# Window attention: keys and values folded by fp32 matmuls in place of three fp16 terms

**Trace summary.** The page is one execution under the profiler, slowest core; times in us unless marked ns, Lnnn a source line. Parts: engine busy times, 40 slices in busy tenths (PEclk is TensorE's granted clock), DMA queues, the critical chain, the costliest instruction groups (busy, mean ns, idle before and its releaser), DMA issues.

```text
span 639.7 us, 24565 instructions; the slowest of 8 cores (614.2 to 639.7 us)
## 1 busy us (share of the span) xinstructions
PE 429.0 (67%) x10151; PEld 359.1 (56%) x10151; DVE 491.0 (77%) x867; ACT 285.9 (45%) x578; POOL 327.6 (51%) x618
## 2 busy tenths in 40 slices
PE   0000000000589998997989899989899989989985
PEld 0000000000277787786868778877787877878764
DVE  2679988889447886886868789777878977978853
ACT  0000000000157674674746576656656757657641
POOL 6000000000567786676666668684857776867710
PEclk9999999999869997998989899888989999989975
DMA  8999999999136989679595878895969987777563
GB/s 238 341 347 347 328 342 347 347 339 334 49 70 156 236 198 230 179 196 201 162 225 135 216 193 193 220 224 152 210 186 214 205 224 196 220 197 213 150 146 112
DMA packets 81875, 141.03 MB, mean 220 GB/s; under 512 B 9570, under 2 KB 58980, under 8 KB 75620
## 3 DMA queue, kind: packets, MB, share of 16 engines
q1 hardware_dynamic: 80640, 138.45, 78.1%
q10 hardware_dynamic: 1124, 1.01, 0.6%
HBM read 76.50 MB, written 25.17 MB: 159 GB/s over the span
## 4 chain that ended last, share of the span: by engine, by line
PE 57%; issue 7%; POOL 6%; DVE 1%; ACT 1%; POOLq 0%; ACTq 0%; DVEq 0%
PE ps L637 53%; PE ps L740 4%; POOL z_b L305 1%; POOL pooled_b L305 1%; POOL z_a L305 1%; POOL kl_a L336 1%; POOL scores L345 1%; POOL pooled_a L305 1%; DVE x_buf L537 0%; DVE folded_v L508 0%; DVE pl L531 0%; ACT folded_k L595 0%; ACT kv L588 0%; POOL k_b L340 0%; DVE kv L501 0%
## 5 line engine op out<-in xcount | busy, mean ns | idle before, releaser
L595 ACT ACTIVATE folded_k<-ps 128x1024 f32<-128x1024 f32 (+1 forms) x128 | 96.8, 808 | 121.0 <-PE ps L637 121.0
L477 DVE BATCH_NORM_STATS2 stats<-stat_x 128x6 f32<-128x512 f32 x192 | 116.5, 675 | 27.9 <-DMA stat_x<-stat_source 27.8
L581 ACT ACTIVATE kh_a<-pooled_a 128x128 f16<-128x128 f32 x64 | 19.9, 311 | 186.6 <-POOL pooled_b L305 186.4
L637 PE MATMUL ps<-ph,vw 96*128 96x64 f16 (+1 forms) x2048 | 92.9, 199 | 3.0 <-DVE pl L531 1.7
L637 PEld LDWEIGHTS ps<-ph,vw 96*128 96x128 f16 (+1 forms) x2048 | 78.2, 107 | 26.2 <-issue 24.0
L501 DVE SCALAR_TENSOR_TENSOR kv<-ps,kv 128x384 f16<-128x384 f32 x64 | 35.7, 558 | 72.4 <-ACT kv L588 72.4
L508 DVE TENSOR_TENSOR folded_v<-ps,folded_v 128x768 f16<-128x768 f32 (+1 forms) x128 | 87.4, 725 | 4.2 <-ACT folded_v L603 4.0
L637 PE MATMUL ps<-pl,vw 96*128 96x64 f16 (+1 forms) x1024 | 87.0, 198 | 0.0
L603 ACT ACTIVATE folded_v<-ps 128x768 f16<-128x768 f32 (+1 forms) x128 | 76.3, 648 | 14.4 <-PE ps L637 9.7
L349 POOL TENSOR_TENSOR rstd<-spread,power 128x2 f32<-128x2 f32 x1 | 0.7, 720 | 150.7 <-DVE spread L491 150.7
L637 PE MATMUL ps<-part,same_group 128*128 128x1 f32 x2 | 0.6, 363 | 115.1 <-DVE part L440 115.1
(11 more groups left out here) (106 smaller groups left out, 1091.3 us busy)
## 6 DMA issues: line engine op xcount, KB each, us to landing
stat_x<-stat_source SPq DMA_DIRECT2D x48, 1024.0 KB, 21.6
vw<-folded_v SPq DMA_DIRECT2D x384, 96.0 KB, 3.7
x_buf<-x SPq DMA_DIRECT2D x64, 384.0 KB, 5.9
y<-x_buf SPq DMA_DIRECT2D x64, 384.0 KB, 4.5
wkv<-Wkv ACTq DMA_DIRECT2D x1, 384.0 KB, 13.3
wq<-Wqt ACTq DMA_DIRECT2D x1, 256.0 KB, 17.0
wo<-Wo ACTq DMA_DIRECT2D x1, 192.0 KB, 8.7
out_bias<-out_bias_hl ACTq DMA_DIRECT2D x8, 0.4 KB, 6.2
```

The source lines that it names most:

```text
L477: last = nc.vector.bn_stats(stats[span][:, at:at + 6], stat_x[k][:, BN * b:BN * b + BN])
L581: nc.scalar.activation(kh_a[k][:], pooled_a[k][:], ACT.Copy)
L595: last = nc.scalar.activation(to, given, ACT.Copy)
L637: return nc.tensor.matmul(o, left, right, start=start, stop=stop, skip_group_check=True)
```

**Timings so far.**

| what | value |
|---|---|
| time, median of 3 runs | 635.39 us (634.78 to 635.54) |
| the profiled execution | 641.4 us, span 639.7 us (slowest core; the others from 614.2) |
| TensorE (PE) busy, share of the span | 429.0 us, 67%, 10151 matmul records |
| VectorE (DVE) busy | 491.0 us, 77% |
| ScalarE (ACT) busy | 285.9 us, 45% |
| GpSimd (POOL) busy | 327.6 us, 51% |
| chain of waits that ended last | PE 57%, issue 7%, POOL 6% |
| PE busy from 500 to 550 us | 46.16 of 50 us, 1169 records, granted clock 1.00 |
| the low part of keys and values (L501, DVE) | 64 operations of 558 ns |
| folded keys, `ps<-kv,wq` (PE) | 2304 records, 60.9 us |
| folded values, `ps<-wo,kv` (PE) | 1152 records, 46.8 us |

**Reference program.**

```python
v = group_norm(x)                                   # 4 images of 256 x 256 x 192, 32 groups
x_w = windows(roll(v, -4))                          # 8 x 8 tokens per window
x_d = max_pool_2x2(x_w)                             # 16 keys per window
q, k, v = x_w @ Wq + bq, x_d @ Wk + bk, x_d @ Wv + bv      # 6 heads of 32
attn = softmax(mask(q * scale @ k.T + relative_bias))
out = (attn @ v) @ Wo + bo
return x + roll(unwindow(out), 4)
```

**Modification.** Keys and values are moved out of PSUM once, by ScalarE, as fp32 (`kv32`); VectorE's operation for the low part is gone, and TensorE waits for ScalarE (`a_kv`) where it waited for VectorE (`v_kv`). `fold_keys` and `fold_values` do one fp32 matmul per product in place of three fp16 ones, with fp32 weights (`wq32`, `wo32`), so the 36 and 18 matmuls of a step become 12 and 6. The fp16 copies of these two weights are no longer made. The folded values are still split in two fp16 parts, and the attention output is still the sum of three fp16 products. The 9 matmuls ahead of the steps have 384 columns in place of 512.

```diff
-        kv16 = pair("kv16_", [128, 2, KV], F16)
+        kv32 = pair("kv32_", [128, KV])
...
-            def low_keys_values(n):
-                dve.wait_ge(a_kv, n + 1)
-                nc.vector.scalar_tensor_tensor(kv16[n % 2][:, 1], acc(P_K, KV), 1.0 / UP, kv16[n % 2][:, 0],
-                                               ALU.mult, ALU.subtract).then_inc(v_kv, 1)
...
-            def high_keys_values(n):
+            def move_keys_values(n):
                 act.wait_ge(p_kv, n + 1)
                 if n >= 2:
                     act.wait_ge(p_fv, n - 1)
-                nc.scalar.activation(kv16[n % 2][:, 0], acc(P_K, KV), ACT.Copy, scale=1.0 / UP).then_inc(a_kv, 1)
+                nc.scalar.activation(kv32[n % 2][:], acc(P_K, KV), ACT.Copy, scale=1.0 / UP).then_inc(a_kv, 1)
...
             def fold_keys(n):
-                kv = kv16[n % 2]
-                pe.wait_ge(v_kv, n + 1)
+                kv = kv32[n % 2]
+                pe.wait_ge(a_kv, n + 1)
                 if n:
                     pe.wait_ge(v_fv, 2 * n)
                 for turn in TURNS:
                     for part in range(2):
-                        for step, (sw, sk) in enumerate(terms):
-                            for h in turn:
-                                rows = head_rows(h, 0)
-                                slot, at = (0, 0) if h < 4 else (2, 256)
-                                last = mm(acc(key_columns(h) + 128 * part, KEYS),
-                                          wq16[rows, slot + sw, 128 * part:128 * part + 128],
-                                          kv[rows, sk, at:at + KEYS], start=step == 0, stop=step == 2)
+                        for h in turn:
+                            rows = head_rows(h, 0)
+                            chunk, at = (0, 0) if h < 4 else (1, 256)
+                            last = mm(acc(key_columns(h) + 128 * part, KEYS),
+                                      wq32[rows, chunk, 128 * part:128 * part + 128],
+                                      kv[rows, at:at + KEYS], start=True, stop=True)
                 last.then_inc(p_fk, 1)
...
             def fold_values(n):
-                pe.wait_ge(v_kv, n + 1)
+                pe.wait_ge(a_kv, n + 1)
...
                 for turn in TURNS:
-                    for step, (sw, sk) in enumerate(terms):
-                        for h in turn:
-                            rows = head_rows(h, CB)
-                            slot, at = (0, 128) if h < 4 else (2, 256)
-                            last = mm(acc(value_columns(h), C), kv[rows, sk, at:at + KEYS], wo16[rows, slot + sw],
-                                      start=step == 0 and h != BIASED, stop=step == 2)
+                    for h in turn:
+                        rows = head_rows(h, CB)
+                        chunk, at = (0, 128) if h < 4 else (1, 256)
+                        last = mm(acc(value_columns(h), C), kv[rows, at:at + KEYS], wo32[rows, chunk],
+                                  start=h != BIASED, stop=True)
                 last.then_inc(p_fv, 1)
```

More of the change, by code:

```diff
@@ L137, in attention_kernel @@
         wkv32, wkv16 = sb("wkv32", [128, 2, KV]), sb("wkv16", [128, 4, KV], F16)
-        wq32, wq16 = sb("wq32", [128, 2, PX]), sb("wq16", [128, 4, PX], F16)
-        wo32, wo16 = sb("wo32", [128, 2, C]), sb("wo16", [128, 4, C], F16)
+        wq32, wo32 = sb("wq32", [128, 2, PX]), sb("wo32", [128, 2, C])
         value_bias = sb("value_bias", [128, 2])
@@ L189, in attention_kernel @@
         v_half, v_pool = sem("v_half"), sem("v_pool")
-        v_kv, v_fv, v_max, v_sum, v_inv, v_p, v_y = (
-            sem(n) for n in ("v_kv", "v_fv", "v_max", "v_sum", "v_inv", "v_p", "v_y"))
+        v_fv, v_max, v_sum, v_inv, v_p, v_y = (
+            sem(n) for n in ("v_fv", "v_max", "v_sum", "v_inv", "v_p", "v_y"))
         p_kv, p_fk, p_fv, p_s, p_sub, p_t, p_av = (
@@ L405, in constants @@
                 dve.wait_ge(s_weight, 16 * 3)
-                for w32, w16 in ((wo32, wo16), (wkv32, wkv16), (wq32, wq16)):
+                for w32 in (wo32, wkv32, wq32):
                     done(nc.vector.tensor_scalar(w32[:], w32[:], UP, None, ALU.mult))
-                    done(nc.vector.tensor_copy(w16[:, 0:4:2, :], w32[:]))
-                    done(nc.vector.tensor_tensor(w16[:, 1:4:2, :], w32[:], w16[:, 0:4:2, :], ALU.subtract))
+                done(nc.vector.tensor_copy(wkv16[:, 0:4:2, :], wkv32[:]))
+                done(nc.vector.tensor_tensor(wkv16[:, 1:4:2, :], wkv32[:], wkv16[:, 0:4:2, :], ALU.subtract))
                 dve.wait_ge(s_const, 16 * 5)
@@ L548, in _ @@
                     pool_keys(j + 4)
-                if inside(j + 2):
-                    low_keys_values(j + 2)
                 if inside(j):
@@ L627, in _ @@
                 if inside(j + 2):
-                    high_keys_values(j + 2)
+                    move_keys_values(j + 2)
                 if inside(j + 1):
@@ L651, in keys_values @@
                 if n:
-                    pe.wait_ge(v_kv, n)
+                    pe.wait_ge(a_kv, n)
                 if n >= 5:
@@ L667, in keys_values @@
                 last.then_inc(p_kv, 1)
-            terms = ((0, 0), (0, 1), (1, 0))
             def fold_keys(n):
-                kv = kv16[n % 2]
-                pe.wait_ge(v_kv, n + 1)
+                kv = kv32[n % 2]
+                pe.wait_ge(a_kv, n + 1)
                 if n:
@@ L708, in score_bias @@
                     pe.wait_ge(a_exp, n)
-                pe.wait_ge(v_kv, min(n + 2, STEPS))
+                pe.wait_ge(a_kv, min(n + 2, STEPS))
                 o = of_scores()
@@ L776, in _ @@
             for _ in range(WARM):
-                mm(acc(P_X, 512), wq16[:, 0, 0:CA], wq16[:, 0:2].rearrange("p s c -> p (s c)"), True, True)
+                mm(acc(P_X, KV), wkv16[:, 0, 0:CA], wkv16[:, 0], True, True)
             for j in range(-2, STEPS + 3):
```

**After the run.** Run time went down by 1.6%.

| | before | after |
|---|---|---|
| time, median | 635.46 us (634.78 to 637.04, 4 runs) | 624.83 us (624.30 to 627.22, 4 runs) |
| ratio after to before | | 0.9843, 95% interval 0.9811 to 0.9876 |
| profiled execution: time, slowest core's span | 641.4, 639.7 us | 624.55, 622.8 us |
| spans of the 8 cores in it | 614.2 to 639.7 us | 615.3 to 622.8 us |

The kernel became 1.6% faster, where 683 us had been forecast. The profiled execution of before lies 6 us above that kernel's median, so its 17 us of distance from the one of after overstates the gain of 10.6 us.

The account below looks back on a forecast made before the run. The prediction took TensorE to bound the kernel where the change acts. To the old kernel's time, 635.46 us, it added 58 us for longer folds and took off 10 us for fewer stalls: 683 us, range 642 to 700.

Parts of the forecast that it names:

- TensorE bounds the kernel: Where the change acts: TensorE's matmuls and transposes take 6.01 us per step without a wait, plus stalls and lower-clock stretches.
- The freed VectorE is worth little: VectorE loses a 558 ns operation per step, but releases nothing late there, so little is gained.
- TensorE starts in order: Folds on TensorE: the next head overlaps only the second record of a matmul, 2.31 us per step, with tails 2.4.
- the rival forecast: Folds on TensorE: all four heads overlap fully, 1.54 us per step, no more than before; about 645 us.
- the term of 58 us: Folds on TensorE: fp32 costs 0.9 us more per step, 58 us over 64 steps.
- The stalls shrink by 10 us: TensorE's issue stalls, 29.3 us in all, shrink as records per step fall from 158 to 140: 10 us off.
- The sign: Whole kernel: chances of 0.90 for slower, 0.03 for within 0.2% and 0.07 for faster.

**Why the prediction was wrong.**

The forecast was 683 us, 58 us for longer folds less 10 us for fewer stalls; measured were 624.8 us against 635.5, ratio 0.984 (0.981 to 0.988). The main cause of the gain: in the kernel before, TensorE ran its instructions faster than they were brought. It stood still at the ends of blocks of 256 instructions, 0.48 us per step on the mean core, and after the longer of these stalls the clock fell to its lower level, 18 us per core. With fp32 folds a step has 18 records fewer, and its floor, the time of a step that nothing disturbs, is 0.54 us longer; the waits fell to 0.07 us per step and the low clock to 2 us. The 35 us of added TensorE work were more than paid: 35 us added and 10.6 gained make some 45 us that came from the stalls and what hangs on them, where the forecast had taken off 10.

Point by point:

- **TensorE bounds the kernel, with a floor of 6.01 us per step and stalls on top: right.** After, the floor is 6.56 us and in the steps the chain of waits is TensorE's nearly throughout.
- **The freed VectorE is worth little: right.** With VectorE's operation for the low part left out of the old kernel, and its matmuls kept in number, it took 634.8 us against 637.4 (ratio 0.994, 0.989 to 0.998).
- **TensorE starts in order, so that a head overlaps only the second record of the one before it, 2.4 us for both folds: wrong.** The records of the four heads run together. TensorE's records of the keys' fold in the kernel after, counted in slices of 40 ns (us, busy, count, clock, DMA share, GB/s):

```profile
405.90:405.94 0.04, 0.03 (x4) 1.00 0.00 0
...
406.06:406.10 0.04, 0.04 (x4) 1.00 0.00 0
...
406.14:406.18 0.04, 0.04 (x8) 1.00 0.00 0
...
406.26:406.30 0.04, 0.04 (x12) 1.00 0.00 0
```

  Four are on their way first, then eight, then twelve (ends are modelled, so a count holds some that have done). In the trace four records start within 20 ns, the next four 0.21 us later, and from there a round every 0.112 us: which fits the first records of four heads and then their second ones, and not the two of one head after each other. Eight rounds are 0.90 us, which is the 4 x 220 ns of the rival forecast that the heads overlap fully; the fold takes 1.09 us from its start to the next matmul's, because the first round is exposed by 0.1 us and the last by about as much. The weight loads of this fold took 188 ns each in fp32, and 97 ns in fp16 before:

```profile
L629 PEld LDWEIGHTS ps<-kv,wq 32*128 32x128 f32 x1536 | 63.9, 188 | 13.4 <-issue 5.5
...
L637 PEld LDWEIGHTS ps<-kv,wq 32*128 32x128 f16 x2304 | 46.8, 97 | 23.8 <-issue 15.1
```

  The Trainium skill ("TensorE: Matmul & The Clock Gate", Weight-path perf modes) says that the automatic fast weight load does not apply to FP32; the trace fits that, with 188 ns against 97 ns for loads of the same width. The same page (Part 3, The mechanism) says that matmuls start and end strictly in program order, with tiles of different rows 4 ns apart; the fp16 fold of before agrees, with starts 3 to 4 ns apart within a round, and the fp32 starts, 7 ns apart, keep an order too, if the two passes are laid out head after head in each pass.
- **So the term of 58 us was mis-sized.** The forecast had the folds at 2.4 us per step; their rows grew from 1.51 to 2.09 us, and the floor from 6.02 to 6.56 us, 35 us in all. The rival in the forecast, full overlap of four heads, had the mechanism right and put the cost at nothing; the true cost lies between.
- **The stalls shrink by 10 us: the step that failed most.** No row stood behind the 10 us, and the true term is about 45, less the few us that may be VectorE's. The stalls hung on the pace: 0.41 us less per step is 26 us on the mean core, and 16 us less at half clock are worth about 8 more. With three matmuls of no use, 0.64 us, added to each step of the old kernel, which is 41 us, it took 642.9 us against 636.1 (ratio 1.017, 1.007 to 1.028), so 23 to 37 of the 41 us came back with no other change. With 17 matmuls per step cut in two at an unchanged floor, the old kernel took 646.9 us against 637.4, while the new one, cut the same way, took 622.8 against 624.8 uncut and lost nearly all its last stalls. The number of instructions counts through the time that a block of them lasts, though that time alone does not tell how many blocks come late. At 5.20 to 5.25 us per block TensorE's stalls at block ends were 0.02 us per step in the new kernel with its matmuls cut in two, 0.20 in the old one with idle work, and 0.33 in the old one with the third product of the folds left out.
- **The sign.** The forecast gave "faster" 7%, by full overlap, fewer stalls and the freed VectorE together, at about 628 us. The time came out near that, but not by that way: the overlap left 35 us of added work, VectorE gave a few us at most, and the stalls with their clock gave some 45 us in place of 10. The nearness of 628 to 624.8 is luck.

The account does not close to the last microsecond. The mean period of a step was 6.78 us before and 6.71 after, 4 us over 64 steps; of the 0.28 us of before that are neither floor nor wait, 18.3 us at half speed explain about 9.2 / 64 = 0.14. The metric takes the slowest core, and there the gain is larger. In the profiled executions the mean of the eight spans fell by 5.1 us (625.0 to 619.9), and the slowest's distance above the mean from 14.7 to 2.9 us; but this execution of before was an uneven one. In the 18 executions of the old kernel beside the experiments the mean of the spans was 629.3 us (13 of them) and 626.2 us (5), with the slowest core 7 us above it, against 619.9 and 3.7 us in the four of the new one. So some 3 us of the gain are evenness, and of the 45 us that the stalls gave, 26 us of waits, 8 of clock and 3 of evenness are accounted for. Stalls that strike the cores unevenly cost the metric more than their mean. What the other 8 us are stays open; VectorE's few us may be among them.

**What to carry to other kernels.**

A gap on TensorE that the profile calls issue, with no semaphore between the two matmuls, is a question to ask: count the instructions between such gaps, and if it is 256 or a multiple, and a packet of instructions has landed shortly before each gap ends, the engine is outrunning its instruction supply. Then fewer and longer instructions can be worth more than their streaming time says, and a slower form of the same sum can be free. Measure how long a block of 256 lasts at the floor: here 4.8 us came with stalls, 5.2 with anything from many to hardly any, and 5.8 with few. Do not take such stalls as a fixed overhead when you add to or take from the engine's time.

**What the runs showed of the hardware.**

- TensorE's instructions came in packets of 16 KB, one per 256 instructions, and only one block ahead: in the traces of all eight kernels no packet landed, in the inner steps, before the block ahead of its own had begun. A block never began less than 1.0 us after its packet had landed, and in the kernel before the next packet landed 3.3 us (median) after the block began, with a tail beyond 5.4. In the kernel after it was 2.6 us. The Trainium skill ("Runtime: NRT & Kernel Launch", Instruction fetch mechanics) says that instruction memory is refilled in 16 KiB blocks of 256 instructions while the present one is executed, and that the cost of a boundary is mostly hidden. The traces agree on the block; on the cost they differ: 61% of the blocks of the kernel before began within 1.7 us of their landing, and the stalls over 0.2 us lasted 0.93 us on average.
- A late block and a late next one went together: in the kernel before the next packet landed 3.8 us (median) after a block that had begun within 1.7 us of its own landing, and 2.9 us after the others.
- The landing is later in some parts of a step than in others: 2.7 us after a block that begins 1.2 to 1.8 us behind the transposes, 4.2 us after one that begins 4.8 to 5.4 us behind them. With the store cut to an eighth these were 2.3 and 4.3 us, so that the late part stayed as late. What delays it stays open.
- fp32 matmuls of four heads on four row groups ran together as fp16 ones do: a round of four records of 128 columns every 112 ns in fp32 and every 56 ns in fp16.
